# Low-rank merge, top-32 attention and long convolution of a four-layer gated kernel: matmul operands, buffers and order changed

## Time and profile before

| what | value |
|---|---|
| time, median of 3 runs | 2570.55 us (2569.45 to 2571.15) |
| the profiled execution's own time | 2569.32 us |
| its span | 2567.6 us |
| TensorE busy | 2117.3 us (82%) |
| VectorE busy | 1688.8 us (66%) |
| ScalarE busy | 1180.5 us (46%) |
| GpSimd busy | 1004.0 us (39%) |
| mean granted TensorE clock | 0.871 |
| merge stage, first DMA issue | at 1161.11 us |
| next stage's first VectorE work | at 1208.80 us |
| top-32 attention, first max8 | at 1900.6 us |
| VectorE busy in 1905 to 2185 us | 243.51 us |
| convolution, TensorE clock | 0.50 |
| convolution, first DMA issue | at 2205.29 us |
| next stage's first DMA issue | at 2267.52 us |

### The profile page before, as it was taken

How to read it: one execution, slowest core, us unless ns; L and a number is a source line. 1 busy time by engine, 2 the same in 40 slices (tenths; PEclk the granted TensorE clock), 3 DMA queues, 4 the chain that set the end, 5 groups by cost and what they waited for, 6 DMA issues and landing times. The chain is left out here.

```text
span 2567.6 us, 48394 instructions
## 1 busy us (share of the span) xinstructions
PE 2117.3 (82%) x16587; PEld 1581.7 (62%) x16587; DVE 1688.8 (66%) x5161; ACT 1180.5 (46%) x2392; POOL 1004.0 (39%) x1262
## 2 busy tenths in 40 slices
PE   5888666995688979995999999979968887887595
PEld 3666546995465646663788788846634444665574
DVE  6999632444799967763666566556569888048563
ACT  3666214663466632220555555546636555134242
POOL 1111073332566738870333333320036655115233
PEclk9999687997799989995999999989967777569698
DMA  7000511114100000002000000000000000410213
GB/s 265 8 10 2 84 50 48 47 47 145 43 8 7 2 1 1 1 3 39 5 6 5 5 6 6 3 1 1 1 10 11 15 12 9 120 41 9 66 49 122
DMA packets 67307, 84.24 MB, mean 33 GB/s; under 512 B 9307, under 2 KB 54973, under 8 KB 66085
## 3 DMA queue, kind: packets, MB, share of 16 engines
q1 hardware_dynamic: 61480, 70.79, 9.4%
q0 software_dynamic: 5632, 10.94, 1.4%
HBM read 55.61 MB, written 26.79 MB: 32 GB/s over the span
## 5 line engine op out<-in xcount | busy, mean ns | idle before, releaser
L1636 POOL TENSOR_TENSOR L_pr<-L_pr,L_rc 128x992 f32<-128x992 f32 (+1 forms) x128 | 130.7, 1042 | 315.1 <-DVE L_rc L1690 315.1
L1675 DVE TENSOR_REDUCE L_mx<-L_S 128x8 f32<-128x992 f32 (+1 forms) x128 | 82.4, 685 | 147.5 <-PE L_S L1836 147.5
L517 ACT ACTIVATE L_pT<-L_T 128x512 f32<-128x512 f32 x256 | 146.7, 603 | 44.6 <-PE L_T L598 42.5
L598 PE MATMUL L_T<-sec_const,L_pr 128*128 128x128 f32 x1024 | 158.5, 291 | 2.1 <-ACT L_pT L517 0.2
L598 PEld LDWEIGHTS L_T<-sec_const,L_pr 128*128 128x128 f32 x1024 | 116.4, 146 | 67.8 <-issue 35.0
L358 POOL TENSOR_TENSOR L_pr<-L_pr,L_mx 128x1024 f32<-128x1024 f32 x64 | 121.4, 1896 | 81.6 <-DVE L_mx L432 81.4
L527 ACT ACTIVATE L_pr<-L_pr 128x1024 f32<-128x1024 f32 x128 | 137.0, 1071 | 12.0 <-POOL L_pr L358 8.9
L1213 DVE TENSOR_TENSOR L0f_hT<-L0f_sg,L0f_U 128x512 f32<-128x512 f32 x72 | 49.5, 688 | 138.3 <-ACT L0f_sg L1287 138.3
L610 PE MATMUL L_O<-L_pT,L_V 128*32 128x128 f32 x2048 | 139.9, 280 | 0.0
L614 PE MATMUL L_O<-L_pT,L_units 128*32 128x128 f32 x2048 | 139.9, 280 | 0.0
L351 POOL TENSOR_TENSOR L_kx<-L_qk,sec_const 128x512 f32<-128x512 f32 x64 | 66.5, 1040 | 176.9 <-ACT L_V L509 176.7
(11 more groups left out here) (574 smaller groups left out, 6219.0 us busy)
## 6 DMA issues: line engine op xcount, KB each, us to landing
conv_Tz<-kpad SPq DMA_DIRECT2D x8, 1024.0 KB, 6.9
sec_f<-in_sec_f SPq DMA_DIRECT2D x1, 6692.0 KB, 21.0
L_ctxT<-in_ctxT SPq DMA_DIRECT2D x32, 192.0 KB, 2.5
tile_in<-L0f_blank SPq DMA_DIRECT2D x1, 5200.0 KB, 32.4
L0f_xg<-tile_in SPq DMA_DIRECT2D x80, 65.0 KB, 1.9
sec_f<-in_sec_f SPq DMA_DIRECT2D x1, 4630.0 KB, 14.2
xnT<-tile_out SPq DMA_DIRECT2D x8, 512.0 KB, 7.1
xn<-tile_out SPq DMA_DIRECT2D x8, 512.0 KB, 7.7
```

What stands on the lines that cost most here:

```text
L517: nc.scalar.activation(pT[:, m % 2, 4 * half:4 * half + 4, :], T[:, slot(i, key, last), :].rearrange("p (j t) -> p j t", j=4), ACT.Identit ...
L598: ins = nc.tensor.transpose(T[:, slot(i, ("t", m, half), last), j * P:(j + 1) * P], pr[:, m % 4, 4 * p + h, :], C.ident)
L1636: ins = nc.gpsimd.tensor_tensor(pr[:, s % 4, :, cols], pr[:, s % 4, :, cols], rc[:, s % 2, j, :].unsqueeze(2).to_broadcast([P, 8, w]), ALU ...
L1675: nc.vector.tensor_reduce(mx[:, s % 2, j, :], S8[:, :, cols], AX.X, ALU.max).then_inc(vec.done, vec.one())
```

```diff
-def gated_experts(nc, C, tag, W, s4, tg):
+def gated_experts(nc, C, tag, W, s4, tg, prefetch):
...
         def _(sp):
+            for dst, from_, landed in prefetch:
+                sp.dma_start(dst, from_).then_inc(landed, 16)
             K.store(sp, C)
...
-def merge_lora(nc, C, x2, w96, x3, dram):
+    QUERY, KEY, VALUE, OUT = range(4)
...
-        bank = a.ps("bank", [P, 2, 512])
...
+        bank = a.ps("bank", [P, 8, 512])
...
+        targets = ((x2["L2_q"], P), (w96["L2_k"], KV), (w96["L2_v"], KV))
+        ctx_rows = ctx_ipa.rearrange("c b t -> c (b t)")
+        def half(x, h):
+            return x[:, 512 * h:512 * h + 512]
+        def quarter(j):
+            return low[32 * j:32 * j + 32, :]
         @block.sync
         def _(sp):
             sp.dma_start(x3.tile, dram["sec_x3"]).then_inc(C.last_landed, 16)
-            sp.dma_start(w32.tile[:, :], dram["w32"]).then_inc(loaded, 16)
-            sp.dma_start(w4.tile[:, :], dram["w4"]).then_inc(loaded, 16)
-            sp.dma_start(ctx_ipa[:, :, :], dram["ctxT"].rearrange("c (b t) -> c b t", b=NB)[:, :, ORG:P]).then_inc(
-                loaded, 16)
-            sp.wait_ge(loaded, 48)
-            sp.wait_ge(done, 1)
-            sp.dma_start(C.v_ipa_dram, v_ipa[:, :]).then_inc(kept, 16)
-            sp.wait_ge(kept, 16)
+            sp.wait_ge(v_kept, 2)
+            sp.dma_start(C.v_ipa_dram, v_ipa).then_inc(C.v_ipa_stored, 16)
         @block.tensor
         def _(pe):
-            pe.wait_ge(loaded, 48)
-            for n, (lhsT, rhs, w, _) in enumerate(pieces):
-                if n >= 2:
-                    pe.wait_ge(scaled, n)
-                m = lhsT.shape[1]
-                nc.tensor.matmul(bank[0:m, n % 2, 0:w], lhsT, rhs, start=True, stop=True).then_inc(product, 1)
+            pe.wait_ge(C.low_landed, 32)
+            for h in range(2):
+                for j, (_, m) in enumerate(targets):
+                    w = quarter(j)
+                    nc.tensor.matmul(bank[0:m, 3 * h + j, :], w[:, 0:m], half(w[:, P:P + INNER], h), start=True,
+                                     stop=True).then_inc(raised, 1)
+            w = quarter(OUT)
+            for c in range(NCH):
+                ins = nc.tensor.matmul(bank[:, 6 + c // 4, (c % 4) * P:(c % 4 + 1) * P], w[:, P + c * P:P + (c + 1) * P],
+                                       w[:, 0:P], start=True, stop=True)
+                if c % 4 == 3:
+                    ins.then_inc(dropped, 1)
+            pe.wait_ge(added, 4)
+            for e in range(4):
+                w = low[32 * e:32 * e + 4, P + INNER:]
+                nc.tensor.matmul(bank[:, e, :], w[:, 0:P], w[:, P:P + 512], start=True, stop=True).then_inc(mixed, 1)
+            pe.wait_ge(added, 6)
+            for h in range(2):
+                nc.tensor.matmul(bank[:, 4 + h, :], ctx_rows, half(w96["L2_vi"], h), start=True, stop=True).then_inc(v_made, 1)
+            pe.wait_ge(added, 8)
+            for c in range(NCH):
+                ins = nc.tensor.matmul(bank[:, 6 + c // 4, (c % 4) * P:(c % 4 + 1) * P], w96["L2_ki"][:, c * P:(c + 1) * P],
+                                       ctx_rows, start=True, stop=True)
+                if c % 4 == 3:
+                    ins.then_inc(k_made, 1)
         @block.vector
         def _(v):
             nc.vector.tensor_scalar(al[:, :], C.rows["alpha"], 1.0 / RANK, None, ALU.mult).then_inc(scaled, 1)
             v.wait_ge(scaled, 1)
+            for h in range(2):
+                for j, (dst, m) in enumerate(targets):
+                    v.wait_ge(raised, 3 * h + j + 1)
+                    nc.vector.scalar_tensor_tensor(out=half(dst, h), in0=bank[0:m, 3 * h + j, :], scalar=al[0:m, j:j + 1],
+                                                   in1=half(dst, h), op0=ALU.mult, op1=ALU.add).then_inc(added, 1)
+            for h in range(2):
+                v.wait_ge(dropped, h + 1)
+                dst = half(x2["L2_o"], h)
+                nc.vector.scalar_tensor_tensor(out=dst, in0=bank[:, 6 + h, :], scalar=al[:, OUT:OUT + 1], in1=dst,
+                                               op0=ALU.mult, op1=ALU.add).then_inc(added, 1)
             v.wait_ge(C.late_landed, 16 * LATE)
...
+            for e in range(4):
+                v.wait_ge(mixed, e + 1)
+                nc.vector.tensor_tensor(C.f2["We"][:, 512 * e:512 * e + 512], bank[:, e, :], C.f2["Wi"], ALU.add).then_inc(
+                    added, 1)
+            v.wait_ge(added, 12)
+        @block.scalar
+        def _(act):
+            act.wait_ge(added, 4)
+            nc.scalar.activation(x2["L2_q"], x2["L2_q"], ACT.Identity, scale=D2 ** -0.5).then_inc(copied, 1)
+            for h in range(2):
+                act.wait_ge(v_made, h + 1)
+                nc.scalar.activation(half(v_ipa, h), bank[:, 4 + h, :], ACT.Identity).then_inc(v_kept, 1)
+            for h in range(2):
+                act.wait_ge(k_made, h + 1)
+                nc.scalar.activation(C.k_ipa[:, 4 * h:4 * h + 4, :], bank[:, 6 + h, :].rearrange("p (c t) -> p c t", c=4),
+                                     ACT.Identity).then_inc(copied, 1)
+            act.wait_ge(copied, 3)
...
+            sp.wait_ge(C.v_ipa_stored, 16)
...
         @block.sync
         def _(sp):
+            for c in range(2):
+                fetch_kernels(nc, sp, C, kernels[c], c)
             for g in range(GROUPS):
...
-                ins.then_inc(exped, 1)
+                    ins.then_inc(exped if j else scores_read, 1)
...
             keep_v(0)
+            rows_in(1)
                 if g + 1 < GROUPS:
                     if k == 0:
-                        rows_in(g + 1)
+                        take(g + 1)
                     if k == 1:
-                        take(g + 1)
+                        keep_qk(g + 1)
                     if k == 2:
-                        keep_qk(g + 1)
-                    if k == 3:
                         keep_v(g + 1)
+                if k == 3 and g + 2 < GROUPS:
+                    rows_in(g + 2)
...
-                pe.wait_ge(exped, done(n - 2))
+                pe.wait_ge(scores_read, done(n - 2))
...
                 if 2 <= s < NB + 2:
                     average(s - 2)
+                if s + 1 < NB:
+                    score(s + 1)
                 if 3 <= s < NB + 3:
                     gather(s - 3)
                 if 4 <= s < NB + 4:
                     make_film(s - 4)
                 if g + 1 < GROUPS:
+                    if k == 0:
+                        turn(g + 1)
                     if k == 1:
-                        turn(g + 1)
+                        project_qk(g + 1)
                     if k == 2:
-                        project_qk(g + 1)
-                    if k == 3:
                         project_v(g + 1)
-                if s + 1 < NB:
-                    score(s + 1)
...
-def convolve(nc, C, xr, y):
...
-        Tz = a.sb("Tz", [P, RING, CD, P])
+        third = a.sb("third", [P, CD, P])
+        kernels = (*first_two, third[:, :, :])
+        z = a.sb("z", [P, 2, 512])
+        Z = a.ps("Z", [P, 2, 512])
         Y = a.ps("Y", [P, 2, 512])
-        fetched = [a.sem(f"fetched{k}") for k in range(RING)]
-        summed, y_a, y_v = a.sem("summed"), a.sem("y_a"), a.sem("y_v")
+        summed, z_ready, turned, y_ready = a.sem("summed"), a.sem("z_ready"), a.sem("turned"), a.sem("y_ready")
         xr3 = xr[:, :].rearrange("p (b d) -> p b d", b=NB)
         y3 = y[:, :].rearrange("p (b d) -> p d b", b=NB)
-        kpad = C.kpad_dram
         block = ctx.enter_context(nc.Block())
         @block.sync
         def _(sp):
-            for c in range(CHUNKS):
+            for c in range(2, CHUNKS):
                 if c >= RING:
                     sp.wait_ge(summed, c - RING + 1)
-                src = bass.AP(tensor=kpad.tensor, offset=kpad.offset + c * CD * 2 * P,
-                              ap=[[1, P], [2 * P, CD], [1, P]])
-                sp.dma_start(Tz[:, c % RING, :, :], src).then_inc(fetched[c % RING], 16)
+                fetch_kernels(nc, sp, C, kernels[c % RING], c)
         @block.tensor
         def _(pe):
+            def turn(c):
+                pe.wait_ge(z_ready, c + 1)
+                if c >= 2:
+                    pe.wait_ge(y_ready, c - 1)
+                for i in range(4):
+                    ins = nc.tensor.transpose(Y[:, c % 2, i * P:(i + 1) * P], z[:, c % 2, i * P:(i + 1) * P], C.ident)
+                ins.then_inc(turned, 1)
             for c in range(CHUNKS):
-                pe.wait_ge(fetched[c % RING], 16 * (c // RING + 1))
+                pe.wait_ge(C.kernels_in[c % RING], 16 * (c // RING + 1))
                 if c >= 2:
-                    pe.wait_ge(y_v if c % 2 else y_a, c // 2)
-                for d in range(CD):
-                    ins = nc.tensor.matmul(Y[:, c % 2, d * NB:(d + 1) * NB], Tz[:, c % RING, d, :],
-                                           xr3[:, :, c * CD + d], start=True, stop=True)
+                    pe.wait_ge(z_ready, c - 1)
```

(106 more changed lines are left out.)

## The result

The changed kernel takes 2499.86 us (2496.97 to 2503.06, 4 runs) against 2570.44 us before (2569.45 to 2571.15): a ratio of 0.9728, 95% interval 0.9717 to 0.974, 70.6 us less.

The account below looks back on a forecast made before the run. The stages follow one another behind barriers, so what each of the three loses comes off the end: 31 + 24 + 31 = 86 us, 2570.5 to 2484.5 us. Predicted 2484 us, range 2467 to 2502 us.

Parts of the forecast that it names:

- Merge, 31 us forecast: Merge stage: the 13.4 us load wait goes and raising products shrink to a few microseconds; 17 us estimated, 31 saved.
- Convolution, 31 us forecast: Convolution: passes about 2 us a chunk plus 1.1 for transposes; loads set it at 3.9; 31 of 62 us remain.
- Attention, 24 us forecast: Top-32 attention: earlier scores and a sooner free bank remove most of VectorE's 31.1 us of score waits; 24 us taken.
- The reserve for GpSimd: Top-32 attention: GpSimd's group-boundary step becomes tight and some wait returns there, so 24 us taken against 31.1 us of waits.
- The forecast's own way to a loss: Attention: VectorE waits for GpSimd, 3 us more in each of 32 blocks, costing 96 us, ending near 2605; slower: chance 0.02.
- 86 us forecast: Whole kernel: merge 31, attention 24 and convolution 31 us saved, taking 2570.5 to 2484.5 us.

## Why the prediction was right in sum and wrong in one of its three terms

The main cause of the 70.6 us is two stages that hold everything behind their barriers. The merge went from 47.7 to 15.5 us and the convolution from 62.2 to 29.6 us, 64.8 us together. The third part, in the top-32 attention, gave nothing: with that attention put back as before the kernel took 2503.18 us (ratio 0.9735) against 2499.86 us (0.9728) with it, ratios to the kernel before with intervals that overlap.

- *Merge, 31 us forecast: 32.2 us.* The forecast took away the wait for the loads and let products of 32 rows run in different row groups at the pace that the first attention had shown, 8 passes in 2.09 us. The four 4-row expert products took exactly that, and the 12 passes of the 32-row raising products 3.7 us instead of 10.6. The forecast gave no shares. With the loads put back to the merge's start the stage took 22.1 us, so 6.6 us are the early load and 25.6 us the rest of the new form: row groups, eight banks, copies shared with ScalarE, and the store that is waited for later (2.7 us by the trace). No run separates these. The load's worth is smaller than the 13.4 us of idle time ahead of the first product: the first product then started 8.4 us after the stage's first issue (before 10.7), and the work behind it went 1.7 us faster, as the granted clock was 1.00 in its four 4-row products and 0.50 with the early load.
- *Convolution, 31 us forecast: 32.6 us.* The forecast said that TensorE's passes would no longer set it and that the loads would, at 3.9 us a chunk. A chunk's passes took 2.02 us at the lower clock (forecast: about 2) and its transposes 1.12 (1.1), while the DMA engines stood at a share of 0.95 and 263 GB/s. With the operands put back and the early fetch kept the stage took 56.6 us, so turning them is worth 26.9 us. The Trainium skill, page TensorEngine Tiling (Array Packing), section When to Use Tiling, names this case: with a right-hand side of 32 columns, swap stationary and streaming operand and tile the columns fourfold. The traces agree: 6.8 us a chunk before, 2.02 us after, both at the lower clock.
- *Attention, 24 us forecast: 1.0 us.* VectorE waited 31 us for scores, and this is the step that failed: "scores straight after `average`, with the bank free sooner, remove most of those waits", as 24 us of time. Most of the waits did go, from 31.0 to 6.6 us. But the steps stayed as long, because VectorE's wait for scores had been one face of a chain that the new order lengthened. In the traces TensorE and ScalarE each work through their program in its order. Scores that wait for ScalarE's exponentials now stood ahead of two small products of older batches (`gather`, weights times values, and film, scale and shift from it), and ScalarE waits for those before it can reach its next exponentials; it waited 56.8 us for `gather` alone, before 1.0. One of the long turns of this ring took 10.9 us; the mean step of a batch stayed at 8.8 us, where VectorE needs 7.6. The late exponentials then reached VectorE by another way: it waited 13.3 us for GpSimd's sums, and its small operation that negates the maximum was stretched from 248 to 551 ns. With `gather` and film moved ahead of average and scores, and nothing else touched, the kernel took 2482.67 us (0.9657, 0.9641 to 0.9673), 17.2 us less than the changed kernel, and the mean step 8.1 us.
- *The reserve for GpSimd.* The forecast held back some microseconds because GpSimd would get tight at the edge of a group. GpSimd did become late, but as a follower: it waited 78.7 us for ScalarE's exponentials (before 44.8), and moving `gather` and film ahead on TensorE, with GpSimd's program as it was, brought that back to 44.9 and VectorE's waits for GpSimd from 13.3 to 8.9 us. The forecast's own way to a loss, VectorE waiting on GpSimd in every batch at 3 us each, thus came in small: 18 waits, 0.4 us a batch.
- *The sum.* 86 us forecast, 70.6 measured; the missing 15.4 are less than the attention's missing 23, as the two large terms came 2.8 us above their forecast, 3.2 us had been gained ahead of the merge and 1.5 us in other stages. The stages ahead of the merge have the same code in all the changed kernels, but for two DMA issues in one, and still ended between 1158.0 and 1164.5 us, so a few microseconds of any such sum are noise. With nothing for the attention the forecast's own terms give 2508.5 us, above its range of 2467 to 2502. The two large terms came 2.8 us above theirs and the attention gave 1.0, which makes 2504.7. Only a further 4.7 us that no step of the forecast names brought the time to 2499.86, 2.1 us inside the range: that last part is luck.

What the earlier release of the bank is worth on its own stays open. With `gather` and film first but the bank released only after all eight exponentials the kernel took 2487.08 us (0.968, 0.9664 to 0.9696), about 6 us more by the ratios than with the early release, with intervals that overlap; in the traces VectorE's waits for scores were 17.7 us instead of 1.9. With the scores last on TensorE and the release early it took 2493.9 us (0.9711), so the release alone did not bring the 24 us either.

## What to carry to other kernels

Before moving an operation up in one engine's program, list what it waits for, and then what other engines wait for behind it: if the first can only follow the second, the move closes a ring, and the wait that it was meant to remove comes back under another name. Compare the length of a step and not only the wait you aimed at. Where a matrix product has a small operand of 32 columns, make that one stationary and let four of them fill the array's columns (here 2.02 us a chunk instead of 6.8); then ask what the loads can deliver, as they will set the time.

## What the runs showed of the hardware

VectorE's negated maximum (4 columns, from SBUF to SBUF) took 169 to 171 ns in 13 of 32 cases in the kernel after. In the other 19 a GpSimd operation had begun 0.05 to 0.82 us before it and was still running; it then took 373 to 1245 ns and ended 0.02 to 0.03 us after that operation. Before the change 5 of 32 were stretched so. Timeline of the kernel after, GpSimd beside VectorE:

```profile
1956.88 1.04 POOL L2351 TENSOR_TENSOR L_kx<-L_kT,sec_const 128x512 f32<-128x512 f32 x1
1956.95 0.99 DVE L2453 TENSOR_SCALAR L_nmax<-L_top 128x4 f32<-128x4 f32 x1
```

VectorE's operation starts 0.07 us after GpSimd's and ends at 1957.94 us, GpSimd's at 1957.92. The max8 and match_replace of the same steps kept their 276 and 274 ns next to GpSimd's work. In the Trainium skill the page SBUF — State Buffer, section SBUF: two separate sides, has VectorE's operations in a two-port mode share a port pair with GpSimd's, held for a whole instruction by whichever starts first. The trace agrees for this pair of operations, though no row shows the mode. In the attention the negated maximum took 17.6 us of VectorE's time instead of 7.9, as the late exponentials had moved GpSimd's work under it: with `gather` and film first on TensorE it was 11.1 us, with the scores last 7.6 us.
